# Transposed scores with the stacked k as weights and q on a block diagonal, the exponentials one slot later

**Trace summary.** One profiled execution on the slowest core, in us unless ns is written; L12 is line 12 of the kernel. 1 busy time (PEld: TensorE's weight loads), 2 busy tenths in 40 slices (PEclk: granted clock), 3 DMA queues, 4 the chain that ended last, 5 costly groups with the idle time before them and its releaser, 6 DMA issues.

```text
span 594.6 us, 13464 instructions
## 1 busy us (share of the span) xinstructions
PE 493.5 (83%) x3982; PEld 389.2 (65%) x3982; DVE 391.4 (66%) x1168; ACT 303.4 (51%) x878; POOL 353.6 (59%) x508
## 2 busy tenths in 40 slices
PE   3479878879898897888887888876999999999950
PEld 2247556556575675565665656654899999999950
DVE  5666586778768868867868857974455554446642
ACT  1014444444435445444445444455577888788840
POOL 5614344543964775685676675493377767556752
PEclk9778799898888999998999988997999999999995
DMA  4313513525335155254254261322122233326522
GB/s 140 90 57 88 147 45 91 142 76 156 110 96 168 63 145 146 69 154 134 72 171 112 82 165 57 108 65 53 46 64 76 76 100 94 86 65 190 182 59 97
DMA packets 71893, 61.52 MB, mean 103 GB/s; under 512 B 10329, under 2 KB 65245, under 8 KB 71824
## 3 DMA queue, kind: packets, MB, share of 16 engines
q1 hardware_dynamic: 65712, 51.15, 30.8%
q0 software_dynamic: 4544, 8.47, 4.4%
q10 hardware_dynamic: 1568, 1.05, 0.6%
HBM read 26.45 MB, written 13.04 MB: 66 GB/s over the span
## 4 chain that ended last, share of the span: by engine, by line
PE 55%; DVE 11%; DMA 9%; issue 8%; ACT 8%; POOL 3%; ACTq 3%; SPq 1%; DVEq 0%; POOLq 0%
PE ps_sc L1418 11%; DMA q_stacks<-shift_t 7%; PE ps_max L1426 6%; PE ps_pv L1426 5%; PE misc L1582 5%; PE ps_pv L1538 4%; PE ps_sc L1507 4%; DVE maxima L1241 3%; DVE z L934 3%; ACTq L860 3%; ACT heads_t L849 2%; PE ps_sc L1511 2%; PE misc L1587 2%; PE ps_max L1479 2%; PE ps_max L1486 2%
## 5 line engine op out<-in xcount | busy, mean ns | idle before, releaser
L843 ACT ACTIVATE probs<-ps_sc 128x512 f32<-128x512 f32 x192 | 113.9, 594 | 172.2 <-PE ps_sc L1507 135.2
L1241 DVE TENSOR_REDUCE maxima<-ps_max 128x2 f32<-128x512 f32 (+1 forms) x192 | 131.7, 686 | 81.0 <-PE ps_max L1488 57.1
L706 POOL TENSOR_SCALAR_AFFINE_SELECT probs<-probs 128x512 f32<-128x512 f32 x128 | 81.4, 640 | 63.9 <-ACT probs L843 62.8
L693 POOL DMA_INDIRECT results<-after_k,row_in x78 | 77.1, 989 | 55.8 <-DVE after_k L1015 41.0
L807 ACT ACTIVATE after_k<-ps_sc,after_k 128x128 f32<-128x128 f32 x312 | 98.5, 374 | 0.3 <-PE ps_sc L1418 0.3
L1418 PE MATMUL ps_sc<-x_in,after_k 128*128 128x128 f32 x624 | 85.0, 280 | 2.5 <-DVE after_k L1008 2.2
L1418 PEld LDWEIGHTS ps_sc<-x_in,after_k 128*128 128x128 f32 x624 | 77.5, 195 | 3.3 <-issue 2.3
L653 POOL DMA_INDIRECT sorted_rows<-rows,slots x64 | 65.7, 1026 | 14.6 <-issue 9.1
L1507 PE MATMUL ps_sc<-q_stacks,k_diags 128*128 128x256 f32 x256 | 67.9, 350 | 7.0 <-DMA q_stacks<-shift_t 6.8
L1008 DVE COPY after_k<-wfc_s 128x644 f32 x78 | 41.3, 529 | 31.0 <-issue 30.9
L1538 PE MATMUL ps_pv<-probs,v_wides 128*32 128x256 f32 (+1 forms) x1024 | 56.7, 340 | 2.7 <-POOL probs L706 2.7
(11 more groups left out here) (158 smaller groups left out, 924.9 us busy)
## 6 DMA issues: line engine op xcount, KB each, us to landing
k_diags<-k_stack SPq DMA_DIRECT2D x64, 128.0 KB
gate_now<-gate_rows SPq DMA_DIRECT2D x16, 320.0 KB, 4.2
row_in<-sorted_rows SPq DMA_DIRECT2D x78, 65.0 KB, 1.9
k_stack<-high SPq DMA_DIRECT2D x32, 128.0 KB, 2.1
q_stacks<-high SPq DMA_DIRECT2D x32, 128.0 KB
x_in<-in_x SPq DMA_DIRECT2D x16, 128.0 KB, 3.0
k_stack<-low SPq DMA_DIRECT2D x16, 128.0 KB, 2.1
q_stacks<-low SPq DMA_DIRECT2D x16, 128.0 KB
```

The lines of the kernel that those rows point to most:

```text
L693: nc.gpsimd.indirect_dma_start(result_dram, bass.IndirectOffsetOnAxis(ap=row_in[m % RING][:, D + 1:D + 2].bitcast(U32), axis=0), y_out[m % ...
L706: nc.gpsimd.affine_select(four, four, [[0, 4], [1, P]], ALU.is_ge, 0.0, base=0, channel_multiplier=-1).then_inc(S["causal_done"], 1)
L843: nc.scalar.activation(probs[:, g % 2, c], ps_sc[u % 2][:], ACT.Exp, scale=SCALE).then_inc(S["exp_done"], 1)
L1241: nc.vector.tensor_reduce(to, of, AX, ALU.max).then_inc(S["max_done"], 1)
```

**Old kernel.**

| what | value |
|---|---|
| time, median of 3 runs | 599.58 us (594.59 to 601.37) |
| profiled execution: time, span | 596.36 us, 594.6 us |
| granted TensorE clock, mean | 0.926 of full |
| TensorE busy | 493.5 us (83%), 3982 matmuls |
| VectorE / ScalarE / GpSimd busy | 391.4 / 303.4 / 353.6 us |
| chain that ended last | PE 55%, DVE 11%, DMA 9% (the shift DMAs 7%) |
| GpSimd, clearing a quarter of one `k_diag` (128x1024) | 1018 ns, 4 in its second clearing |
| stretch from 120 to 360 us | 41 groups of heads, so 23.4 us a step of four |

**Reference program.**

```python
q = _apply_rope(proj(WQ_w, WQ_b), cos, sin)      # [b, 16 heads, 256, 8]
k = _apply_rope(proj(WK_w, WK_b), cos, sin)
scores = jnp.einsum('bhqd,bhkd->bhqk', q, k) / jnp.sqrt(8)
scores = jnp.where(causal[None, None, :, :], scores, -jnp.inf)
attn = jax.nn.softmax(scores, axis=-1)
out = jnp.einsum('bhqk,bhkd->bhqd', attn, v)
```

**Modification.**

- `scores` no longer takes `k_diag` as weights and `q_stack` as moving data, in four matmuls of 256 and four of 128 columns a group. Its weights are the stacked k, and its moving data is q on a block diagonal of its own, `q_diag`: three matmuls of 512 columns, one for each pair of key half and query half that the causal mask leaves. The causal select then acts on units 0 and 1 and not on 0/1 and 2.
- `q_diag` is filled by four more DMAs a step from `q_stack` (`spread_q`); `k_stack` has three buffers in place of one; q's zero rows are no longer written. The shifts go into two partitions of `q_diag`, in two DMAs a group in place of one.
- `LAG` is 8 in place of 7, `TILES_AT` 9 in place of 8. The turning of the shifts is filled one slot later, but ScalarE takes it out in the same slot, ahead of the head outputs.
- Normalisations, sorts and the addition of EPS move (the latter from GpSimd to VectorE), and buffers share memory with others to make room. GpSimd clears `q_diag` and two more `k_stack` buffers in the first steps.

```diff
-LAG = 7
+LAG = 8
...
 USES = {
-    0: [('sh3', -1)],
-    1: [('attnT', -2), ('kr', 1)],
+    1: [('sh3', -1), ('attnT', -2), ('kr', 1)],
     2: [('qr', 1)],
-    3: [('wo', -2), ('sh0', 0)],
-    6: [('sh1', 0), ('zT', 2)],
-    7: [('z2T', -2)],
-    8: [('v', 1)],
-    9: [('router', -2), ('sh2', 0)],
+    3: [('wo', -2)],
+    4: [('sh0', 0)],
+    7: [('sh1', 0), ('z2T', -2)],
+    8: [('zT', 2), ('v', 1)],
+    9: [('router', -2)],
+    10: [('sh2', 0)],
     11: [('heads0', -1), ('heads1', -1)],
...
-RESIDUAL_AT, NORMALISE_AT, LOGITS_AT = 4, 6, 10
+RESIDUAL_AT, NORMALISE_AT, LOGITS_AT = 4, 5, 10
+NORMALISE_NEXT_AT = 7
-TILES_AT = 8
+TILES_AT = 9
...
+                def spread_q():
+
+                    if s.has(1):
+                        s.wait(sp, S["stacked"], 1, STACKED, STACKED)
+                        s.wait(sp, S["score_mm"], -1, UNITS, UNITS)
...
+                        for w in range(4):
+                            at = slice(ROWS * w, ROWS * (w + 1))
+                            sp.dma_start(q_diag[(s.t + 1) % 2][at, :, w, :].bitcast(F32), q_stack[(s.t + 1) % 2][at].bitcast(F32)
+                                         ).then_inc(S["q_spread"], 16)
...
                 for g in range(GROUPS):
                     nc.gpsimd.memset(k_diags[:, 1, g].bitcast(F32), 0.0).then_inc(S["zeroed"], 1)
+
+            def clear_second():
+
+                for g in range(GROUPS):
+                    nc.gpsimd.memset(q_diags[:, 1, g].bitcast(F32), 0.0).then_inc(S["zeroed"], 1)
...
-                    act_e.dma_start(shift_rows_of(q_stack[(s.t + d) % 2])[:, g, :], shift_t[g % 2][:].bitcast(F32)).then_inc(S["shift_in"], 16)
+                    s.wait(act_e, S["q_spread"], d, SPREAD, SPREAD)
+                    for f in range(2):
+                        at = WAYS - 1 + f * ROWS // 2
+                        act_e.dma_start(q_diag[(s.t + d) % 2][at:at + 1, g].bitcast(F32), shift_t[g % 2][4 * f:4 * f + 4].bitcast(F32)
+                                        ).then_inc(shift_in[g % 2], 16)
...
+                    for name, d in USES.get(n, []):
+                        if name[:2] == "sh" and s.has(d):
+                            take_out(name, d)
                     if n in HEADS_OUT_AT and s.has(HEADS_OUT_AT[n][1]):
                         heads_out(*HEADS_OUT_AT[n])
                     for name, d in USES.get(n - 1, []):
-                        if s.has(d):
+                        if name[:2] != "sh" and s.has(d):
                             take_out(name, d)
...
-                    q, ks = q_stack[(s.t + d) % 2], k_diag[(s.t + d) % 2]
-                    bank = ps_sc[u % 2]
-                    if c < 2:
-                        for n in range(2):
-                            last = nc.tensor.matmul(bank[:, n * T:(n + 1) * T], ks[:, g, 2 * c + n, 0:P], q[:, g, :],
-                                                    start=True, stop=True)
-                    else:
-                        for w in range(4):
-                            last = nc.tensor.matmul(bank[:, w * P:(w + 1) * P], ks[:, g, w, P:T], q[:, g, P:T],
-                                                    start=True, stop=True)
+                    keys, late = ((0, 0), (1, 1), (0, 1))[c]
+                    last = nc.tensor.matmul(ps_sc[u % 2][:].rearrange("p (w q) -> p w q", w=4),
+                                            k_stack[(s.t + d) % 3][:, g, keys * P:(keys + 1) * P],
+                                            q_diag[(s.t + d) % 2][:, g, :, late * P:(late + 1) * P], start=True, stop=True)
```

More of the change, by code:

```diff
@@ L171, in exp_unit @@
     return ((n - LAG) % UNITS, -1 if n < LAG else 0)
-STACKED = 16 * 4
+STACKED = 16 * 3
 SPREAD = 16 * 4
-SHIFTED = 16
+SHIFTED = 32
 def before(name, s):
@@ L274, in block_program @@
         k_diag = [k_diags[:, n] for n in range(2)]
-        k_stack = sb("k_stack", [P, GROUPS, T], F32R)
-        zero_row = sb("zero_row", [8, T], F32R)
+        k_stacks = sb("k_stacks", [P, 3, GROUPS, T], F32R)
+        k_stack = [k_stacks[:, n] for n in range(3)]
+        with nc.sbuf_tensor("q_diags", [P, 2, GROUPS, 4, T], F32R) as q_diags:
+            pass
+        after_e = sb("after_e", [P, 2 * GROUPS * 4 * T])
+        q_diag = [q_diags[:, n] for n in range(2)]
         maxima = sb("maxima", [P, TILES, HEADS])
@@ L316, in block_program @@
         taken = sb("taken", [1, EXPERTS])
-        over = sb("over", [1, EXPERTS, GROUP_TILES[0]])
+        over = rope_t[0:1, 0, 0:EXPERTS * GROUP_TILES[0]].rearrange("p (e n) -> p e n", e=EXPERTS)
         tiles_of = sb("tiles_of", [1, EXPERTS])
@@ L322, in block_program @@
         jumps = sb("jumps", [1, 2, EXPERTS + 1])
-        reached = sb("reached", [1, ROW_TILES[0], EXPERTS + 1])
-        jumped = sb("jumped", [1, ROW_TILES[0], EXPERTS + 1])
+        reached, jumped = [t[0:1, 0:ROW_TILES[0] * (EXPERTS + 1)].rearrange("p (n e) -> p n e", n=ROW_TILES[0])
+                           for t in (turned_a, turned_b)]
         reached_n = sb("reached_n", [1, ROW_TILES[0]])
@@ L394, in block_program @@
         x_loaded = [sem(f"x_loaded{n}") for n in range(2)]
+        shift_in = [sem(f"shift_in{n}") for n in range(2)]
         xres_loaded = [sem(f"xres_loaded{n}") for n in range(2)]
@@ L457, in _ @@
             sp.dma_start(x_in[1][:], x_v[1]).then_inc(x_loaded[1], 16)
-            sp.dma_start(causal_s[:], causal).then_inc(S["loaded_m"], 16)
-            for dst, src in ((wo_s[:], wo), (bo_s[:], bo.broadcast_to([P, D])), (router_s[:], router)):
+            sp.dma_start(causal_s, causal).then_inc(S["loaded_m"], 16)
+            for dst, src in ((wo_s[:], wo), (bo_s, bo.broadcast_to([P, D])), (router_s[:], router)):
                 sp.dma_start(dst, src).then_inc(S["loaded_o"], 16)
@@ L477, in emit @@
                     sp.wait_ge(S["zeroed"], 3)
-                    sp.dma_start(shift_rows_of(k_stack), rows[:].rearrange("p n r -> p (n r)")[0:8, 0:GROUPS * T].rearrange(
+                    sp.dma_start(shift_rows_of(k_stack[0]), rows[:].rearrange("p n r -> p (n r)")[0:8, 0:GROUPS * T].rearrange(
                         "p (g t) -> p g t", g=GROUPS)).then_inc(S["ones_in"], 16)
@@ L498, in stack_k @@
                         s.wait(sp, S["low_done"], 1, 2, 1)
-                        s.wait(sp, S["k_spread"], 0, SPREAD, SPREAD)
+                        s.wait(sp, S["score_mm"], -2, UNITS, UNITS)
+                        if s.t == 0:
+                            sp.wait_ge(S["zeroed"], 14)
                         for n, part in enumerate((high, low, high)):
-                            sp.dma_start(way(k_stack, n), part[:, 1, :].bitcast(F32)).then_inc(S["k_stacked"], 16)
+                            sp.dma_start(way(k_stack[(s.t + 1) % 3], n), part[:, 1, :].bitcast(F32)).then_inc(S["k_stacked"], 16)
                 def stack_q_high():
@@ L507, in stack_q_high @@
                         if s.t == -1:
-                            sp.wait_ge(S["zeroed"], 5)
-                        s.wait(sp, S["score_mm"], -1, UNITS, UNITS)
-                        q = q_stack[(s.t + 1) % 2]
+                            sp.wait_ge(S["zeroed"], 4)
+                        s.wait(sp, S["max_mm"], -1, UNITS, UNITS)
+                        s.wait(sp, S["q_spread"], -1, SPREAD, SPREAD)
                         for n in range(2):
-                            sp.dma_start(way(q, n), high[:, 0, :].bitcast(F32)).then_inc(S["stacked"], 16)
-                        sp.dma_start(shift_rows_of(q), zero_row[:].bitcast(F32).rearrange("p (o t) -> p o t", o=1).broadcast_to([8, GROUPS, T])
-                                     ).then_inc(S["stacked"], 16)
+                            sp.dma_start(way(q_stack[(s.t + 1) % 2], n), high[:, 0, :].bitcast(F32)).then_inc(S["stacked"], 16)
                 def stack_q_low():
@@ L525, in spread_k @@
                         s.wait(sp, S["k_stacked"], 1, 48, 48)
+                        s.wait(sp, S["max_mm"], -1, UNITS, UNITS)
                         if s.t == -1:
                             sp.wait_ge(S["ones_in"], 16)
-                            sp.wait_ge(S["zeroed"], 9)
+                            sp.wait_ge(S["zeroed"], 8)
                         if s.t == 0:
-                            sp.wait_ge(S["zeroed"], 18)
+                            sp.wait_ge(S["ones_in"], 48)
+                            sp.wait_ge(S["zeroed"], 22)
                         for w in range(4):
                             at = slice(ROWS * w, ROWS * (w + 1))
-                            sp.dma_start(k_diag[(s.t + 1) % 2][at, :, w, :].bitcast(F32), k_stack[at].bitcast(F32)).then_inc(S["k_spread"], 16)
+                            sp.dma_start(k_diag[(s.t + 1) % 2][at, :, w, :].bitcast(F32), k_stack[(s.t + 1) % 3][at].bitcast(F32)
+                                         ).then_inc(S["k_spread"], 16)
+                def spread_q():
+                    if s.has(1):
+                        s.wait(sp, S["stacked"], 1, STACKED, STACKED)
```

(58 more changed lines are left out.)

76 lines of the change are left out of this document (34 added, 42 removed).

**Outcome.** New time over old: 1.0136, so slower.

The kernel after takes 605.13 us (median of 10 runs) beside 594.91 us for the kernel before on the same chips: the ratio is 1.0136, with a 95% interval of 1.0079 to 1.0192. The ratio leaves out four slower executions of the kernel after (610 to 616 us, at a granted clock of 0.90 to 0.92), so it isn't the quotient of the two medians. The kernel after is a little slower. The profiled execution took 601.71 us, with a span of 599.9 us.

The account below looks back on a forecast made before the run. It took TensorE as fullest in the attention steps, with VectorE next: half of 39 us saved, some 20 us, less 3 us for clearings and 2 us for later tiles, nets 15 to 17 us, so 583 us (range 567 to 600).

Parts of the forecast that it names:

- the net: Whole kernel: some 20 us gained at the end, less 3 us and 2 us of costs, leaves 15 to 17 us.
- the 39 us of TensorE's time: Attention steps: 30 us from shorter score matmuls over 64 groups plus 9 us from the wait for the shift DMA.
- clearings: First steps: about nine more clearings of 1 us each by GpSimd, partly hidden, costing 3 us.
- the later tiles: Expert tiles start one slot later, costing 2 us.
- way to the other side: ScalarE: two shift issues of 0.57 us delay exponentials 0.6 us a group, waits remain; about 608 us, slower chance 0.11.
- the 583 us: Whole kernel: the predicted time after the change, with a range of 567 to 600 us.
- The matmul term: Transposed scores: three matmuls of 0.435 us replace 1.77 us a group, 0.47 us less, 30 us over 64 groups.
- The wait for the shift DMA: Attention steps: 5.9 us over 41 groups, 9 us over all; the deeper lag should remove most.
- I count on half: Attention steps: VectorE's little free time and the remaining chain let only some 20 us of 39 reach the end.
- 38 us lost against 30 us gained: Slower case: ScalarE holding up exponentials by 0.6 us in 64 groups outweighs the matmul gain, giving about 608 us.

**Why the forecast was wrong.**

**The main cause.** The new schedule put two pieces of work in front of what TensorE waits for. With both put back (ScalarE takes the heads out before it issues the shift DMAs, VectorE normalises the next sequence two slots earlier) and everything else as in the change, the kernel took 572.0 us, 0.961 of the kernel before; with the change as it is, it is 1.014. That is 5.2% of the time, some 31 us (28 us between two executions at a granted clock of 0.941 and 0.942). ScalarE's order put back alone gave 0.989, the normalisation alone 0.993. The first is the larger loss, which the two ratios hide because the first was taken at a lower clock. At 0.931 the kernel with ScalarE's order put back took 584.0 us and the change as it is 606.1 us, 22 us apart; at 0.942 the kernel with the normalisation put back took 591.4 and the change as it is 599.7 us, 8 us apart.

**The step that failed** is the net: half of the 39 us of TensorE's time reaching the end, less 3 us for clearings and 2 us for the later tiles, "15 to 17 us". It counted no new wait: the moves in the slots stood in the sum with nothing, though the forecast itself named ScalarE's issues as its way to the other side. It said nothing at all of the normalisation's move from slot 5 to slot 7. There it stands behind the search for the top experts on VectorE, and TensorE waited for it 17.8 us between 120 and 360 us, where a similar wait had been 2.7 us. The waits for the head outputs were 24.2 us, where the head transposes had waited 3.1 us before. Together the two grew by 36 us in a stretch in which the change removed 17.9 us of waits for the shifts and, by 0.25 us a group, 10 us of matmul time. (The forecast also started from 599.6 us, the median of three executions; the kernel before took 594.9 us over ten. This shifts the 583 us, not the sign.)

**The matmul term had the right sign and was sized twice too large.** The forecast took 0.47 us a group from the mean busy time of the maxima's matmuls of 512 columns (0.435 us). Measured, the new matmuls were busy for 0.508 us each and a group gained 0.25 us. By an estimate from the clocks of the two stretches (1.77 us times 0.94 / 0.97, less 1.52 us) only 0.20 us of it are the form. The kernel before shows why, in its own timeline: a pair of 256 columns stood for 0.48 us, and so does one of 512 in the kernel after; only the four of 128 columns, 0.64 us, were dearer. From the timeline of the kernel before (start, duration, what):

```profile
257.48 0.48 PE L1507 MATMUL ps_sc<-q_stacks,k_diags 128*128 128x256 f32 x2
...
259.49 0.64 PE L1511 MATMUL ps_sc<-q_stacks,k_diags 128*128 128x128 f32 x4
```

And from that of the kernel after:

```profile
257.31 0.48 PE L1546 MATMUL ps_sc<-q_diags,k_stacks 128*128 128x512 f32 x1
```

In these rows two of a group's three units gained nothing. And the mean of a matmul in another place in the order was not the price of this one. With the form alone changed in the kernel before, the score matmuls read the same two tensors in the same shape as the maxima's, and they were busy for 0.513 us in the mean, those of the maxima's line that reads them in the same pattern for 0.430 us. So the operands aren't what makes the difference; what in the place does, no run shows. The Trainium skill (Perfetto Trace Analysis, Matmuls) has it that larger matmuls are more efficient than smaller ones; these rows agree from 128 to 512 columns (0.64 to 0.48 us for the same 512), and not from 256 to 512 (0.48 us both). With the form alone changed in the kernel before, the kernel took 586.9 us, 9 us less than before on that chip, where 64 times 0.25 is 16 us: about half, the share that the forecast had assumed.

**The wait for the shift DMA** was expected mostly to go, 9 us over all. It went: from 5.7 us in the stretch to none that the waits list, and with it the wait for the shifts themselves, 12.7 us down to 0.5 us, which the forecast hadn't counted as a gain.

**"I count on half"** of the expected gain for VectorE's sake. In the kernel with both placements put back, VectorE is busy for 206 of 240 us, and the gain is 23 us over the kernel before. TensorE then waits 13.6 us of the 240 for VectorE. As a reading of the next limit this was sound.

**The way to the other side**, to which the forecast gave a chance of 0.11, was nearly the one that came. It had two issues of 0.57 us on ScalarE ahead of the head outputs, and that is the larger of the two losses: with one of the two issued, TensorE's waits for the heads fell from 24.2 to 13.2 us and the ratio from 1.014 to 0.995; with both issued behind the heads it was 0.961, and at a clock of 0.942 the time fell from 599.7 to 576.5 us. But it let them hold up the exponentials, and had the waits for the shifts remain. What they held up is the copy of `heads_t`, for which the next weighing and the head transposes wait. Its 608 us is 1.014 times the 599.6 us it started from, the very ratio that was measured; that is luck, since it set 38 us lost against 30 us gained, where the runs show about 30 us lost (22 and 8) against 23 us gained. By the diff and the 0.57 us alone it deserved more than 0.11.

**The clearings** were put at 3 us; no run isolates them. The first heads came 0.8 us later after than before, but with the same clearings and ScalarE's order put back they came 2.7 us earlier (50.4 and 53.1 us), so the 0.8 us are no measure of them. The later expert tiles were put at 2 us; no run isolates this either. The first expert matmul came 10.4 us behind the sixteenth sequence's first heads after and 10.8 us before, so no loss is seen there.

**What to carry to other kernels.**

A DMA issue took 0.57 to 0.59 us of ScalarE's order here, and what stood behind it waited: put it behind the outputs that another engine waits for. When a change moves entries of a slot table, price every move by what it now stands behind on its own engine and by who waits for it, since two such moves here outweighed a sound gain. To price a matmul of another shape, compare whole units of the same work in the timeline (a pair of 256 columns against one of 512), not the mean busy time of a line elsewhere. And when the executions of two kernels differ in granted clock, compare those at about the same clock: the order of the two losses here can't be seen from the ratios alone.

**What the runs showed of the hardware.**

Two DMA issues in a row on ScalarE's queue stood for 1.19 us, against 0.57 us for one, and ScalarE's next instruction came 1.32 us after the one ahead of them: the issues don't overlap, although each carries only 4 KB (the single issue of the kernel before carries 8 KB).

The granted clock of TensorE, whose two levels are 1.2 and 2.4 GHz, doesn't simply follow how full the engine is. From 120 to 360 us its mean was 0.97 of full in the kernel after, with 47.8 us idle; 0.92 with the heads first, with 33.3 us idle; 0.96 with both placements put back, with 30.0 us idle. The row of the heads-first kernel:

```profile
120.00:360.00 240.00, 206.71 (x1494) 127.62 (x1494) 196.51 (x616) 114.36 (x268) 152.99 (x228) 0.92 0.51 141
```

It passes only 3% more matmuls than the kernel after (1494 against 1456) in 14.5 us more busy time. Part of what the shorter waits gave was spent in matmuls at the lower clock. The time follows this clock from one execution to the next: the kernel after took 598.4 us at 0.943 and 606.1 us at 0.931. No run here shows what made the clock fall.
